# Second edge layer of a graph kernel: matmuls interleaved with the next pair's outer products, instead of in a block of their own

## What was changed

The `group` matmuls of a pair no longer stand in one block behind the pair's last outer products. Behind each outer product of the next pair stand two of them, so that 32 go with its 16 tiles; those of the last pair run in a block after the loop (`tail`). ScalarE copies a pair's result two batches later instead of one, and fold and store of a batch come four batches later instead of three, now ahead of the other steps of their turn. Number, shapes and operands of all instructions stay, but for the waits.

```diff
--- before.py
+++ after.py
@@ -580,7 +580,7 @@
         idx_in, gathered, eh_in, stored = sems[0:4], sems[4:8], sems[8:12], sems[12:16]
         masked, made, summed, g_done, g_sb, s_sb, grouped, pj_sb, folded, out_sb, held_sp, held_pool = sems[16:28]
 
-        def skewed(eng, *steps):
+        def skewed(eng, *steps, tail=None):
 
             for i in peeled(eng, BODIES, ahead=2):
                 for h in range(L):
@@ -589,6 +589,8 @@
                             f(i, i * L + h - lag, h - lag)
                         elif not is_first(i):
                             f(i - 1, i * L + h - lag, h - lag + L)
+            if tail is not None:
+                tail()
             for late in range(max(lag for _, lag in steps)):
                 for f, lag in steps:
                     if lag > late:
@@ -688,6 +690,14 @@
                            m.mask[h][:, t, :], start=True, stop=True)
                 s.then_inc(summed, 1)
 
+            def group(matmuls, pair):
+
+                for x in matmuls:
+                    d, j = x // 4, x % 4
+                    last = mm(m.ps_pj[pair][D * j:D * (j + 1), :], m.en2[:, x, :], m.g[pair][:, x, :, :],
+                              start=(d == 0), stop=(d == D // 4 - 1))
+                return last
+
             def outer(i, n, h):
 
                 pe.wait_ge(eh_in[h], i * 16 + 16)
@@ -698,20 +708,21 @@
                     pe.wait_ge(g_sb, n * TC + t + 1)
                     mm(m.ps_g[:, t % 4, :], m.eh[h][:, t * K:(t + 1) * K], m.spread[t // TS][:, t % TS, :, :],
                        start=True, stop=True).then_inc(g_done, 1)
-
-            def group(i, n, h):
-                if h % 2 == 0:
-                    return
-
-                pe.wait_ge(g_sb, n * TC + TC + 4)
-
-                pe.wait_ge(pj_sb, n)
-                out = m.ps_pj[h // 2]
-                for d in range(D // 4):
-                    for j in range(4):
-                        last = mm(out[D * j:D * (j + 1), :], m.en2[:, 4 * d + j, :],
-                                  m.g[h // 2][:, 4 * d + j, :, :], start=(d == 0), stop=(d == D // 4 - 1))
-                last.then_inc(grouped, 2)
+                    if is_first(i) and h < 2:
+                        continue
+
+                    if t == 0 and h % 2 == 0:
+                        pe.wait_ge(g_sb, n * TC + 4)
+                        pe.wait_ge(pj_sb, n - 1)
+                    first = (h % 2) * D // 2 + 2 * t
+                    last = group((first, first + 1), 1 - h // 2)
+                    if t == TC - 1 and h % 2 == 1:
+                        last.then_inc(grouped, 2)
+
+            def last_group():
+                pe.wait_ge(g_sb, BODIES * L * TC + 4)
+                pe.wait_ge(pj_sb, BODIES * L - 1)
+                group(range(D), 1).then_inc(grouped, 2)
 
             def fold(i, n, h):
 
@@ -730,7 +741,7 @@
                 mm(m.ps_out, m.s[h], after, start=True, stop=True).then_inc(folded, 1)
 
             if edge_matrices:
-                skewed(pe, (sum_rows, 0), (outer, 0), (group, 1), (fold, 3))
+                skewed(pe, (fold, 4), (sum_rows, 0), (outer, 0), tail=last_group)
             else:
                 for i in peeled(pe, BODIES):
                     for h in range(L):
@@ -779,7 +790,7 @@
                 act.dma_start(m.part_dram[bass.ds(n * TC * WN, TC * WN), :], m.part[h]).then_inc(stored[h], 16)
 
             if edge_matrices:
-                skewed(act, (copy_sums, 0), (copy_outer, 0), (copy_groups, 1), (store, 3))
+                skewed(act, (store, 4), (copy_sums, 0), (copy_outer, 0), (copy_groups, 2))
             else:
                 for i in peeled(act, BODIES):
                     for h in range(L):
```

## The program it belongs to

```python
def _L1_gnn_ref(n_feat, e_feat, src, dst, ..., en1_w, en1_b, en2_w, en2_b, conv_bias, ...):
    out = relu(n_feat @ lin0_w.T + lin0_b)                      # (6250, 32)
    h = out
    eh = relu(e_feat @ en1_w.T + en1_b)                         # (200000, 128)
    w_e = (eh @ en2_w.T + en2_b).reshape(-1, 32, 32)
    for _ in range(6):
        msg = einsum('ei,eio->eo', out[src], w_e)
        agg = segment_sum(msg, dst, num_segments=6250) + conv_bias
        h = _gru_cell(relu(agg), h, ...)
        out = h
    return out
```

## The kernel as it stood

| | |
|---|---|
| median of 3 runs | 36739.01 us |
| lowest, highest | 36729.63, 36747.47 us |
| the profiled execution | 36729.78 us, span 36728.0 us |
| mean granted clock of TensorE | 0.756 |
| busy: TensorE matmul / weight load | 19902.6 us (54%) / 10179.8 us (28%) |
| busy: VectorE / ScalarE | 10180.9 us (28%) / 10380.0 us (28%) |
| busy: GpSimd | 26121.3 us (71%) |

### One profiled run, no edit

One profiled execution on the slowest core, in us unless ns is written; L12 is line 12 of the kernel. 1 busy time (PEld: TensorE's weight loads), 2 busy tenths in 40 slices (PEclk: granted clock), 3 DMA queues, 4 the chain that ended last, 5 costly groups with the idle time before them and its releaser, 6 DMA issues. The chain is left out here.

```text
span 36728.0 us, 465905 instructions
## 1 busy us (share of the span) xinstructions
PE 19902.6 (54%) x139128; PEld 10179.8 (28%) x139128; DVE 10180.9 (28%) x14422; ACT 10380.0 (28%) x27640; POOL 26121.3 (71%) x23430
## 2 busy tenths in 40 slices
PE   5557111111113888788788878878887888111011
PEld 3324000000001443344344434434443443001000
DVE  7655000000001333333333333333333333000000
ACT  0004000000001444344344434434443444000000
POOL 6870775775775887688688768868886886676775
PEclk8779555555556999899899989989998998555555
DMA  2115114114114224222422332252224225014014
GB/s 62 23 24 185 15 15 17 15 15 17 15 15 31 55 55 52 50 54 55 48 55 54 53 50 56 55 47 55 55 54 49 55 55 50 15 15 17 15 15 17
DMA packets 2058079, 1520.36 MB, mean 41 GB/s; under 512 B 1419487, under 2 KB 1801927, under 8 KB 2054464
## 3 DMA queue, kind: packets, MB, share of 16 engines
q0 software_dynamic: 749568, 390.42, 16.0%
q1 hardware_dynamic: 878380, 953.21, 8.7%
q10 hardware_dynamic: 430032, 175.29, 1.8%
HBM read 1250.48 MB, written 253.52 MB: 41 GB/s over the span
## 5 line engine op out<-in xcount | busy, mean ns | idle before, releaser
L610 POOL DMA_INDIRECT sb_xs<-node_rows,sb_idx x21824 | 24135.1, 1106 | 9744.8 <-issue 6621.1
L699 PE MATMUL banks<-sb_spread,sb_eh_sb 128*128 128x512 f32 x23808 | 11787.3, 653 | 2016.3 <-DVE sb_spread L662 1934.8
L662 DVE TENSOR_TENSOR sb_spread<-sb_xs,sb_mask 128x2048 f32<-128x2048 f32 x2976 | 6698.8, 2292 | 11679.0 <-DMA sb_xs<-node_rows,sb_idx 11066.6
L762 ACT ACTIVATE sb_g<-banks 128x512 f32<-128x512 f32 x11904 | 7064.3, 597 | 5600.8 <-PE banks L699 5568.5
L687 PE MATMUL banks_s<-sb_mask,sb_xs 128*32 128x16 f32 x43648 | 997.1, 203 | 11781.1 <-DMA sb_xs<-node_rows,sb_idx 11776.7
L699 PEld LDWEIGHTS banks<-sb_spread,sb_eh_sb 128*128 128x128 f32 x23808 | 4838.2, 209 | 7854.2 <-issue 7268.0
L756 ACT ACTIVATE sb_s<-banks_s 32x32 f32<-32x32 f32 x10912 | 2048.2, 188 | 13054.9 <-PE banks_s L687 12536.0
L647 DVE TENSOR_TENSOR sb_mask<-sb_meta_t,sb_node 128x128 f32<-128x128 f32 x2728 | 785.0, 288 | 11947.6 <-PE banks_s L687 11859.5
L687 PEld LDWEIGHTS banks_s<-sb_mask,sb_xs 128*32 128x32 f32 x43648 | 727.8, 129 | 12061.2 <-issue 11424.2
L712 PE MATMUL banks_p<-sb_g,sb_en 128*32 128x256 f32 x47616 | 2723.6, 381 | 1.9 <-ACT sb_g L762 1.9
L271 POOL DMA_INDIRECT slots<-sb_rows,sb_slot_u x1600 | 1985.5, 1241 | 700.2 <-issue 696.2
(11 more groups left out here) (182 smaller groups left out, 8512.7 us busy)
## 6 DMA issues: line engine op xcount, KB each, us to landing
sb_eh_sb<-eh SPq DMA_DIRECT2D x1488, 512.0 KB
sb_xs<-node_rows,sb_idx POOLq DMA_INDIRECT x21824, 2.3
eh<-sb_eh_sb ACTq DMA_DIRECT2D x248, 512.0 KB, 3.2
sb_idx<-sb_src_t SPq DMA_DIRECT2D x2728, 4.0 KB, 1.7
parts<-sb_part ACTq DMA_DIRECT2D x2728, 16.0 KB, 1.4
sb_g<-parts SPq DMA_DIRECT2D x44, 992.0 KB
slots<-sb_zeros SPq DMA_DIRECT2D x16, 2294.0 KB, 45.8
sb_rowin<-slots SPq DMA_DIRECT2D x248, 148.0 KB, 3.3
```

The lines of the kernel that those rows point to most:

```text
L610: nc.gpsimd.indirect_dma_start(m.xs[h][:, t * D:(t + 1) * D], None, m.node_dram, bass.IndirectOffsetOnAxis(ap=m.idx[h][:, t:t + 1], axis=0 ...
L662: V.tensor_tensor(m.spread[q], m.xs[h].rearrange("s (t i) -> s t i", i=D)[:, tiles, :].unsqueeze(3) .broadcast_to([P, TS, D, WN]), m.mask[ ...
L699: mm(m.ps_g[:, t % 4, :], m.eh[h][:, t * K:(t + 1) * K], m.spread[t // TS][:, t % TS, :, :], start=True, stop=True).then_inc(g_done, 1)
L762: nc.scalar.activation(m.g[h // 2][:, :, (h % 2) * TC + t, :], m.ps_g[:, t % 4, :].rearrange("k (i n) -> k i n", n=WN), copy).then_inc(g_s ...
```

## Measured

Change in run time: +6.1%.

The kernel became slower: 38988.52 us (38973.24 to 39003.75, 8 runs) against 36738.86 us (36719.78 to 36760.74, 8 runs) in the same comparison; ratio 1.0612, 95% interval 1.0601 to 1.0624. That is 2250 us, or 1.51 us for each of the 1488 batches.

What follows compares the result with a forecast made beforehand. GpSimd's gathers were taken to bound the kernel at 12.3 us per batch, with TensorE within that. 36739 + 10 (pass ends) + 30 (gather stall) = 36780 us, range 36620 to 37050.

Steps and rivals of the forecast that it cites:

- What bounded the passes before: Six edge-network passes: GpSimd's gathers set the pace, eight per batch, 8 x (1.24 + 0.30) = 12.3 us.
- TensorE's need after the change: Per batch in the passes: 8.83 + 1.83 us plus 0.3 to 1.2, so 11 to 12 us, within GpSimd's 12.3.
- Nothing in a batch waits for TensorE: GpSimd's eight-gather batch: no wait for TensorE, so smoothing TensorE shortens only a wait of TensorE and ScalarE.
- The stall of gathers under VectorE: Gathers during VectorE's spreads: later outer products part spread halves and add 0.02 us per batch, 30 us in all.
- Lags and the end of a pass: End of each of six passes: fold and store of one more batch add 1 to 2 us, about 10 us.
- the rival that I priced myself: Spreads start in a phase stalling gathers 0.1 us less per batch, 1488 times, giving 36590 us; faster had 0.14.

## Looking back

### Why the prediction was wrong

**What bounded the passes before: right.** I said that GpSimd's gathers set the pace, 12.3 us per batch, and that TensorE had slack. In a stretch of 500 us the kernel before made 325 gathers, 12.3 us per batch, with TensorE's outer products 0.86 us apart at the high clock. Of VectorE's waits in 2000 us, 1129.5 us were for gathered data and 36.6 for TensorE. Three kernels with quite different TensorE schedules (the second-layer matmuls in one block, in fours, or replaced by full-array ones) all took 36500 to 36542 us, where the kernel before took 36583 us on the same chip.

**TensorE's need after the change: wrong, and this decided the result.** I moved the 64 instructions of a pair's second-layer matmuls at their price in one block, 3.66 us per pair of batches, which is 1.83 us per batch and 0.23 us for the two matmuls behind each outer product. The main cause of the slowdown is that these two matmuls cost 0.75 us there (from one outer product to the next it is 1.61 us instead of 0.86), 0.52 us more per tile, 4.2 us per batch of eight tiles. TensorE then needs 8 x 1.61 + about 1.1 us for folds, row sums and the wait for ScalarE's copy = 14.0 us, measured as 13.9 us per batch (287 gathers in 500 us), more than GpSimd's 12.3. The first 2.5 us or so of the 4.2 were slack, the other 1.6 us show. Over whole passes it was 12.5 us per batch before and 14.0 after: the 248 batches of a pass took 3104 us from the first outer product to the last, then 3478 us, and six times the difference is 2240 of the 2250 us measured. With the 32 matmuls of a pair put back into one block, and everything else as changed, the kernel took 36541.77 us against 36583.16 us before on the same chip, a ratio between 0.9979 and 0.9998.

The 0.52 us have two parts:

- *Width, 0.2 us.* A second-layer matmul writes 32 output partitions and uses 32 of the array's 128 columns. The block goes round four such column groups, and matmuls on different ones run side by side: 3.66 us for 32 matmuls is 0.46 us for each four, about the 0.43 us that one alone streams. A piece, the two matmuls behind one outer product, has only two groups at work and still takes 0.43 us, twice its share of 0.23. With both matmuls of a piece on the same columns it took 0.86 us, the tile 2.04 us and the kernel 44005 us. With four in a piece, on four column groups, the four cost no more than the two. The Trainium skill, in "TensorE: Matmul & The Clock Gate", section "Measured speedup vs the span model", has matmuls on separate tiles of the array take the time of one plus about 4 ns for each further one. The trace is near it: the piece of four took 0.76 us and the piece of two 0.75, so 5 ns for each further one, to within the rows' rounding.
- *The change of form, 0.3 us.* Going from full-array matmuls to 32-column ones and back costs 0.32 us. It appeared in all three kernels that alternate: with two matmuls (0.75 - 0.43), with two on the same columns (1.18 - 0.86) and with four (0.76 - 0.43, or 0.33). It vanished, with 0.86 + 0.43 = 1.29 us per tile, when one full-array matmul stood in place of the two, in a kernel that leaves the second layer's result out. For its second-layer matmuls the kernel before paid it once per pair of batches, the changed one sixteen times. About 0.1 us of it stands in front of each of the two changes. Another 0.1 us follows because the outer product's first weights, which between full-array matmuls load up to 0.43 us ahead, now load only when the outer product starts: its second instruction then starts 0.53 us after the first instead of 0.43. What is left, some 0.02 us, is the same for the 32-column weights. The Trainium skill, in "TensorEngine Tiling (Array Packing)", section "Key Properties", says that changing the tiling mode drains TensorE, while changing the tile within a mode does not; these runs fit that, since the cost comes with each change of form and neither with other weights nor with another column group. That a drain is what fills the 0.1 us in front of a change no row shows, and it stays the page's statement.

**"Nothing in a batch waits for TensorE": true before, false after.** In the same 2000 us VectorE's spreads waited for gathered data before (1100.0 us, against 48.3 us for TensorE) and for TensorE after (1167.4 us, against 40.6 us for data). GpSimd is reached by a detour: index loads stand in SyncE's queue behind `eh` loads, which wait for old outer products, and GpSimd's wait for index loads grew from 28.6 to 182.4 us in 2000 us, 1.3 us per batch.

**The stall of gathers under VectorE: larger than forecast, but without effect.** I had feared that late outer products part the two halves of a spread and lengthen gathers. The halves were parted (VectorE waited for outer products 253 times in 2000 us), and gathers took 1299 ns instead of 1238, 0.5 us per batch, 25 times the 0.02 us that I allowed. That the one caused the other is not shown: with both second-layer matmuls of a piece on the same columns the halves were parted too, and gathers took 1130 ns. It does not set the time, since GpSimd also waits 1.3 us per batch for its indices.

**Lags and the end of a pass: as good as nothing, as forecast.** The later fold and store were put at 10 us in all. With them kept and the block restored nothing was lost; the kernel was even 41 us faster than before, so the 10 us themselves are not seen.

**The range** was built around GpSimd as the only pace. TensorE's estimate, 11 to 12 us against 12.3, left only 0.3 to 1.3 us, and I gave the 1.83 us for the moved matmuls, which became 8 x 0.75 = 6.0, no error of its own. The lower end, 36620 us, also left out the 36590 us of the rival that I priced myself.

### To carry to other kernels

The price of a matmul, read in a block of like ones, did not hold outside the block: ask how many of them ran side by side, and what stands next to them. Here matmuls on 32 columns were cheapest in pieces that fill all four column groups, put rarely between full-array ones. In fours behind every second outer product the interleaving fitted under the gathers (36500 us), but it gained little or nothing over the block, as GpSimd sets the pace in both. When two engines' needs per batch lie within 10% of each other, the sum for the second one decides, so take it from the finest rows there are.

### What the runs showed of the hardware that I had not expected

- Two or four 32-column matmuls between full-array ones cost 0.32 us beyond their streaming at the high clock, whether they lie on one column group, on two or on four. About 0.1 us stands in front of each change, and the first weights behind it load only when the new form starts, which costs the 128-column ones another 0.1 us. Between full-array matmuls of different operands nothing measurable is lost (0.86 us and 0.43 us for 512 and 256 streamed elements), and weights load up to 0.43 us ahead.
- Two 32-column matmuls on neighbouring column groups take as long as four, and half as long as two on the same columns (0.43 against 0.86 us).
- TensorE's granted clock was at its upper level of 2.4 GHz (1.00) inside a changed pass (20000 to 22000 us), where it was busy 98% of the time. It was 0.92 on average before (20000 to 20500 us), when TensorE waited about 2 us ahead of many blocks of outer products. The slower kernel had the better clock.
